# Criss-cross attention on 16 images: values through a ring and back from HBM in two halves, row products between value tiles, half-array products

### Which function is being tuned?

```python
q = einsum('bchw,oc->bohw', x, Wq) + bq      # 64 channels
k = einsum('bchw,oc->bohw', x, Wk) + bk
v = einsum('bchw,oc->bohw', x, Wv) + bv      # 512 channels
e_h = where(eye, -1e30, einsum('bchw,bcgw->bhwg', q, k))   # along the column
e_w = einsum('bchw,bchu->bhwu', q, k)                      # along the row
att = softmax(concatenate([e_h, e_w], axis=3), axis=3)
out = einsum('bcgw,bhwg->bchw', v, att[..., :64]) + einsum('bchu,bhwu->bchw', v, att[..., 64:])
return gamma * out + x                       # x: (16, 512, 64, 64) float32
```

### What does the change do?

Value tiles go through a ring of 16 slots and are written to HBM; `v_cols` reads them back whole, rows 0 and 1 of every four after half of the value tiles, rows 2 and 3 after all. Eight row pairs are applied between value tiles, the eight others after them. Probabilities are no longer block-diagonal: each line is multiplied on 64 partitions, with 64 columns, the two lines of a tile into different PSUM banks. The column pairs of an image carry the first four query and key splits of the next one. The keys of a column similarity come as adjacent pairs. Half of the maxima of |x| move behind the second half of the queries' and keys' units.

```diff
@@ SyncE
-                sp.wait_ge(v_stored, b * (HALF * 32) + HALF * 32)
-                sp.wait_ge(pt_lo, b * len(APPLY) + 2)
-                for what, n in BEHIND_V:
-                    if what == "col":
-                        column_tiles(b, n)
...
+            def columns(m, first, start, n, signal):
+                for r in (first, first + 1):
+                    for k in range(2):
+                        line = v_dram[r, k]
+                        sp.dma_start(
+                            v_cols[m][64 * k + r:64 * k + 64:4].rearrange("p (o e) c n -> p o (e c n)", o=4)[
+                                :, :, 2 * C * start:2 * C * (start + n)],
+                            bass.AP(line.tensor, line.offset + 2 * C * start,
+                                    [[8 * LINE, H // 4], [HALF // 4 * 2 * C, 4], [1, 2 * C * n]])
+                        ).then_inc(cols_loaded[signal], 16)
...
+                    if v == TILES // 2 - 1:
+                        for stored_part in v_stored:
+                            sp.wait_ge(stored_part, b * 128 + 64)
+                        columns(m, 0, 0, 8, 0)
+                for stored_part in v_stored:
+                    sp.wait_ge(stored_part, b * 128 + 128)
+                columns(m, 2, 0, 4, 0)
+                columns(m, 2, 4, 4, 1)
+                if following:
+                    for i in range(UNITS):
+                        sp.wait_ge(out_mm, b * PAIRS + ROW_PAIRS + 2 * i + 2)
+                        load(b + 1, 1 - m, i)
+                sp.wait_ge(added, b * (2 * PAIRS) + 2 * PAIRS)
+                for c in range(CH):
+                    for q in range(4):
+                        store(b, m, c, q)
@@ TensorE
-            return ap(part[:, t:t + 1], [(HALF, 2), (1, 2), (W, H)])
...
+                            keys = [ap(part[:, pair:pair + 1], [(HALF, 2), (W, H), (1, 2)])
+                                    for part in (k_high, k_low)]
...
-                            v_high_part, v_low_part = (v[:, c, P * part:P * part + P] for part in range(2))
-                            p_high, p_low = (pt[:, g % 2, part, k] for part in range(2))
-                            pe.matmul(dst, v_high_part, p_high, start=True, stop=False)
-                            pe.matmul(dst, v_high_part, p_low, start=False, stop=False)
-                            last = pe.matmul(dst, v_low_part, p_high, start=False, stop=True)
...
+                for a, v in enumerate(values_of):
+                    for c in range(CH):
+                        first = 64 * (2 * c + a) if q < ROW_PAIRS else 256 * a + 64 * c
+                        for p_part, v_part in ((0, 0), (1, 0), (0, 1)):
+                            for k in range(2):
+                                line = slice(64 * k, 64 * k + 64)
+                                probabilities = pt[line, g % PT_RING, p_part, P * k4 + 64 * a:P * k4 + 64 * a + 64]
+                                last = pe.matmul(ps[:, out_bank(q) + k, first:first + 64],
+                                                 v[line, c, P * v_part:P * v_part + P], probabilities,
+                                                 start=(p_part == 0 and v_part == 0), stop=(v_part == 1))
+                last.then_inc(out_mm, 1)
...
+                for v in range(TILES):
+                    values(b, v)
+                    if v in SET_AT_TILE:
+                        transposes(b, SET_AT_TILE[v])
+                    if v in EARLY_PAIRS:
+                        apply(b, m, EARLY_PAIRS[v])
+                for q in range(len(EARLY_PAIRS), ROW_PAIRS):
+                    apply(b, m, q)
...
+                for i in range(ROW_PAIRS):
+                    apply(b, m, ROW_PAIRS + i)
+                    if following and i in MORE_QK:
+                        qk_split(b + 1, MORE_QK[i])
+                if following:
+                    for s in range(len(MORE_QK), SPLITS):
+                        qk_split(b + 1, s)
@@ VectorE
+            def units(b, m, first):
                 for i in range(UNITS):
...
+                    split_next(b, m, 2 * i + AHEAD, first)
+                    split_next(b, m, 2 * i + AHEAD + 1, first)
+                    qk_rest(b, m, i)
+                    if i >= UNITS // 2:
+                        largest(b, m, i - UNITS // 2)
```

More of the change, by code:

```diff
@@ L48, in criss_cross, with whole_at @@
     PIX = H * W
-    assert CQ == 64 and H == W == 64 and C == CH * P and bqk.shape[0] == P
+    assert CQ == 64 and H == W == 64 and C == CH * P and B % 2 == 0 and bqk.shape[0] == P
     UNITS = 8
[L51 to L69, removed]
+    U_PIX = 8 * W
+    SPLITS = 2 * UNITS
+    S_PIX = U_PIX // 2
+    TILES = HALF
+    GROUPS = 8
+    SETS = 8
+    ROW_PAIRS = 16
+    PAIRS = 2 * ROW_PAIRS
+    COL_ORDER = [i // 2 + 8 * (i % 2) for i in range(ROW_PAIRS)]
+    I_ORDER = (0, 2, 4, 6, 1, 3, 5, 7)
+    ROW_ORDER = [I_ORDER[i // 2] + 8 * (i % 2) for i in range(ROW_PAIRS)]
+    V_RING = 16
+    V_BANKS = 3
+    PT_RING = 4
+    MORE_QK = {9: 0, 11: 1, 13: 2, 15: 3}
+    LOW_AFTER = {10: 1, 13: 3}
+    AHEAD = 4
     POOL_QK = (0, 2, 5, 8, 11, 14)
[L71 to L74, removed]
     STATS = 12
-    PITCH = W + 2
-    v_dram = nc.dram_tensor("v_dram", (H, PITCH, 2 * C), F16, kind="Internal").ap()
+    LINE = HALF * 2 * C + 2048
+    def whole_at(p):
+        return p + 2 + 2 * (p // 2)
+    EARLY_PAIRS = {13 + 4 * (n // 2) + n % 2: n for n in range(8)}
+    SET_AT_TILE = {11: 0, 19: 1, 28: 2, 29: 3, 30: 4, 31: 5}
+    SET_AT_PAIR = {12: 6, 15: 7}
+    v_dram = nc.dram_tensor("v_dram", (H, 2, LINE), F16, kind="Internal").ap()
     with ExitStack() as ctx:
@@ L85, in sem, with shared @@
             return ctx.enter_context(nc.semaphore(name))
+        def shared(*tensors):
+            made = []
+            for name, shape, dt in tensors[:-1]:
+                with nc.sbuf_tensor(name, shape, dt) as t:
+                    made.append(t)
+            name, shape, dt = tensors[-1]
+            return made + [sb(name, shape, dt)]
         wv_hi = sb("wv_hi", [P, CH, C], F32R)
@@ L243, in by_row, with rows_of @@
[L243 to L250, removed]
-            return ap(part[:, t:t + 1], [(HALF, 2), (1, 2), (W, H)])
[L254 to L259, removed]
+        def rows_of(m, first, n):
+            return xs[m][:, :, first:first + n, :].rearrange("p c h w -> p c (h w)")
@@ new lines, in qk_rows, with v_rows, unit_of, unit_of_q @@
+        def qk_rows(m, s):
+            return rows_of(m, 4 * s, 4)
+        def v_rows(m, j):
+            return ap(xs[m][:, 0, first_row(2 * j), :], [(PIX, CH), (HALF // 2 * W, 2), (1, P)])
+        def unit_of(part, i):
+            return part[:, U_PIX * i:U_PIX * i + U_PIX]
+        def unit_of_q(part, i):
+            a, first = divmod(8 * i, HALF)
+            return ap(part[:, P * first + W * a:P * first + W * a + 1], [(P, 8), (1, W)])
+        def by_row(part):
+            return part.rearrange("p (h w) -> p h w", w=W)
@@ new lines, in qk_slot, with v_slot, by_tile, v_tile @@
+        def qk_slot(s):
+            hi, lo = (split_hi, split_lo) if s % 4 < 2 else (more_hi, more_lo)
+            return hi[:, s % 2], lo[:, s % 2]
+        def v_slot(s):
+            return split_hi[:, s % 2], split_lo[:, s % 2]
+        def by_tile(part):
+            return part.rearrange("p c (e n) -> p c e n", e=2)
+        def v_tile(v):
+            return v_ring[:, v % V_RING]
+        def first_row(v):
+            return HALF * (v // 2 % 2) + HALF // 2 * (v % 2) + 2 * I_ORDER[v // 4]
@@ L269, in pt_bank @@
[L269 to L285, removed]
@@ new lines, in criss_cross, with wait_qk_split, wait_v_split @@
+        N_POOL = len(POOL_QK) + SPLITS
+        N_DVE = SPLITS - len(POOL_QK)
+        def wait_qk_split(eng, b, s):
+            eng.wait_ge(hi_split, b * (2 * SPLITS) + s + 1)
+            n = sum(by_dve(s) == by_dve(i) for i in range(s + 1))
+            if by_dve(s):
+                eng.wait_ge(lo_split, b * N_DVE + n)
+            else:
+                eng.wait_ge(lo_split_pool, b * N_POOL + n)
+        def wait_v_split(eng, b, s):
+            eng.wait_ge(hi_split, b * (2 * SPLITS) + SPLITS + s + 1)
+            eng.wait_ge(lo_split_pool, b * N_POOL + len(POOL_QK) + s + 1)
@@ new lines, in wait_qk_slot, with wait_v_slot, qk_low @@
+        def wait_qk_slot(eng, b, s, first):
+            if s >= 4:
+                eng.wait_ge(qk_mm, b * SPLITS + s - 3)
+            elif not first and s < 2:
+                eng.wait_ge(v_mm, b * TILES - 2 + 2 * s)
+            elif not first:
+                eng.wait_ge(pt_mm, b * SETS)
+        def wait_v_slot(eng, b, s):
+            if s < 2:
+                eng.wait_ge(qk_mm, b * SPLITS + SPLITS - 3 + s)
+            else:
+                eng.wait_ge(v_mm, b * TILES + 2 * s - 2)
+        def qk_low(eng, b, m, s, first):
+            hi, lo = qk_slot(s)
+            eng.wait_ge(hi_split, b * (2 * SPLITS) + s + 1)
+            eng.wait_ge(x_loaded[s // 2], b * 16 + 16)
```

(270 more changed lines are left out.)

469 lines of the change are left out of this document (150 added, 319 removed).

### What did one profiled run look like?

One profiled execution on the slowest core, in us unless ns is written; L12 is line 12 of the kernel. 1 busy time (PEld: TensorE's weight loads), 2 busy tenths in 40 slices (PEclk: granted clock), 3 DMA queues, 4 the chain that ended last, 5 costly groups with the idle time before them and its releaser, 6 DMA issues.

```text
span 3635.1 us, 67569 instructions
## 1 busy us (share of the span) xinstructions
PE 3124.2 (86%) x24064; PEld 2678.0 (74%) x24064; DVE 2283.0 (63%) x2648; ACT 1952.8 (54%) x3347; POOL 1407.7 (39%) x903
## 2 busy tenths in 40 slices
PE   6988989898897988979879798897978979789796
PEld 5777777777777777777767777787777877778776
DVE  5566665766657656576565765657556575565755
ACT  4645556455564555645456454565545645456453
POOL 4434344333344333443334433344333443344432
PEclk9999999999999999999999999999999999999998
DMA  4392653927539275392743927448283482835736
GB/s 142 82 267 88 169 187 86 294 61 183 178 84 290 58 182 177 91 287 62 191 166 91 284 61 209 146 121 256 70 211 132 126 252 70 228 121 134 238 76 203
DMA packets 514379, 577.63 MB, mean 159 GB/s; under 512 B 37344, under 2 KB 431072, under 8 KB 514016
## 3 DMA queue, kind: packets, MB, share of 16 engines
q1 hardware_dynamic: 493536, 539.36, 51.4%
q10 hardware_dynamic: 20480, 33.57, 3.4%
HBM read 270.80 MB, written 268.44 MB: 148 GB/s over the span
## 4 chain that ended last, share of the span: by engine, by line
PE 64%; issue 9%; DMA 9%; DVE 6%; ACT 4%; POOL 4%; ACTq 2%; SPq 1%; DVEq 0%; POOLq 0%
PE ps L413 14%; PE ps L414 14%; PE ps L415 14%; DMA v_ring<-v_dram 8%; PE ps L467 6%; PE ps L468 5%; PE ps L517 4%; PE ps L519 4%; PE ps L518 4%; POOL split_lo L311 3%; DVE xs L756 2%; ACT split_hi L539 2%; ACTq L546 2%; DVE split_lo L311 1%; DVE more_lo L311 1%
## 5 line engine op out<-in xcount | busy, mean ns | idle before, releaser
L311 POOL TENSOR_TENSOR split_lo<-xs,split_hi 128x1024 fp32r<-128x1024 f32 x288 | 743.6, 2584 | 1227.7 <-ACT split_hi L539 958.3
L413 PE MATMUL ps<-wv_hi,split_hi 128*128 128x512 f32 x2048 | 829.2, 405 | 104.4 <-POOL split_lo L311 104.4
L706 DVE SCALAR_TENSOR_TENSOR v_rows<-ps,v_mul,v_rows 128x512 f16<-128x512 f32 x512 | 376.6, 748 | 723.9 <-ACT v_rows L598 721.9
L415 PE MATMUL ps<-wv_hi,split_lo 128*128 128x512 f32 x2048 | 825.9, 403 | 0.0
L414 PE MATMUL ps<-wv_lo,split_hi 128*128 128x512 f32 x2048 | 823.3, 402 | 0.0
L598 ACT ACTIVATE v_rows<-ps,v_mul 128x512 f16<-128x512 f32 x512 | 346.0, 682 | 543.6 <-PE ps L415 542.3
L539 ACT ACTIVATE split_hi<-xs 128x1024 fp32r<-128x1024 f32 x368 | 385.7, 1052 | 387.3 <-PE ps L415 296.0
L413 PEld LDWEIGHTS ps<-wv_hi,split_hi 128*128 128x128 f32 x2048 | 396.1, 193 | 211.9 <-issue 106.2
L517 PE MATMUL ps<-pt,v_ring 128*128 128x128 f16 x2048 | 383.2, 229 | 193.3 <-DMA v_ring<-v_dram 171.3
L766 DVE SCALAR_TENSOR_TENSOR xs<-ps,out_mul,xs 128x512 f32<-128x512 f32 x512 | 369.2, 775 | 256.6 <-PE ps L519 256.1
L414 PEld LDWEIGHTS ps<-wv_lo,split_hi 128*128 128x128 f32 x2048 | 395.6, 193 | 95.6
(11 more groups left out here) (91 smaller groups left out, 6220.8 us busy)
## 6 DMA issues: line engine op xcount, KB each, us to landing
xs<-x_dram SPq DMA_DIRECT2D x256, 512.0 KB, 8.4
v_dram<-v_rows SPq DMA_DIRECT2D x1024, 128.0 KB, 2.4
v_ring<-v_dram SPq DMA_DIRECT2D x512, 256.0 KB, 6.4
out_dram<-xs SPq DMA_DIRECT2D x256, 512.0 KB, 6.5
k_high<-k_high ACTq DMA_DIRECT2D x128, 128.0 KB, 2.6
k_low<-k_low ACTq DMA_DIRECT2D x128, 128.0 KB, 3.0
wv_t_sb<-wv_t_dram SPq DMA_DIRECT2D x1, 1024.0 KB, 6.8
wv_sb<-wv_dram SPq DMA_DIRECT2D x1, 1024.0 KB, 9.5
```

The lines of the kernel that those rows point to most:

```text
L311: eng.tensor_tensor(by_row(slot("lo", s)), x_tiles(m, rows_of(s)), by_row(slot("hi", s)).bitcast(F32), ALU.subtract).then_inc(lo_split_poo ...
L413: pe.matmul(dst, lh, rh, start=(c == 0), stop=False)
L415: last = pe.matmul(dst, ll, rh, start=False, stop=(c == CH - 1))
L706: dve.scalar_tensor_tensor(out=v_tile(m, t)[:, :, P:2 * P], in0=v_bank(t), scalar=v_mul[:, 0:1], in1=v_tile(m, t)[:, :, 0:P], op0=ALU.mult ...
```

### How fast was the old version?

| What | us |
|---|---|
| Median of 3 runs | 3631.11 (3626.29 to 3643.89) |
| Profiled execution | 3636.92, its span 3635.1 |
| TensorE matmuls busy | 3124.2 (86%) |
| VectorE busy | 2283.0 (63%) |
| ScalarE busy | 1952.8 (54%) |
| GpSimd busy | 1407.7 (39%) |
| DMA | 577.63 MB, 159 GB/s mean |

### What was expected?

Bounds: TensorE for values, VectorE for remaining pairs, queries and keys. Stages summed to 200 us per image; sixteen images plus some 60 us gave about 3260, put at 3290 us because more stages share one engine; range 3110 to 3560.

### What happened to the run time?

Change in run time: +3.3%.

The changed kernel takes 3755.7 us in the median (3750.49 to 3765.95, 4 runs); the kernel before took 3637.5 us beside it. The ratio is 1.0327, 95% interval 1.0282 to 1.0372. The profiled execution took 3755.14 us, its span is 3753.3 us.

What follows compares the result with a forecast made beforehand.

Steps and rivals of the forecast that it cites:

- 48 half-array matmuls take no longer than two adds: Assumption for the row and column pairs left after the value stage: VectorE's two adds of 0.77 us each bound a pair.
- The sum: Forecast per image: 85 us values, 16 early pairs, 4 softmax delay, 37 pairs, 2 waits, 39 queries and keys, 17 similarities: 200 us.
- 25 us an image: Column products to the last add: forecast stage time, with 16 column pairs bound by VectorE's adds.
- The wait for the columns: Before the column products: waiting for columns read back from HBM, 19.9 us in two images before, largely goes; 2 us of waits left.
- Queries, keys and similarities: Behind the last add to the end of the column similarities: 39 us of queries and keys plus about 17 of similarities per image.
- The 39 us of queries and keys: Behind the last add: VectorE's splits, differences and maxima, estimated 34 us, plus first eviction's wait for a store, estimated 5 us.
- a gain from adjacent keys: Column similarities, 64 matmuls per image at 465 ns before: with two keys adjacent in memory, similarities were counted at 12 to 20 us.
- Values and row products: Value stage with eight row pairs between its tiles and the row pairs after it: forecast 117 us per image.
- The range: Forecast of the whole kernel's time: 3110 to 3560 us around 3290 us; chance 0.16 of slower by over 0.5%.
- slow half-array matmuls: Strongest way to be slower: half-array matmuls don't run side by side, a pair takes 2.7 instead of 1.55 us, ending near 3800 us.

### Why was the prediction wrong?

The forecast was 3290 us, about 10% faster; the kernel took 3755.7 us, 3.3% more than before. The main cause of the slowdown is TensorE's stops for instructions in the column stage: half-array products put the same columns into twice as many matmuls, and TensorE stopped 57 times for 0.6 to 5.8 us, and each stop ended 1.2 to 1.7 us after a 16 KB packet of instructions had come. With the column products alone put on the full array (which leaves the two lines of a tile summed) the kernel took 3684.4 us, and the 137.8 us of such gaps were gone. The second cause is GpSimd's order behind the last add: it reordered queries, which waits for stores, ahead of low parts of x that TensorE needed. With that moved behind two more of these parts alone, the kernel took 3716.0 us. With both (and the maxima moved, which alone gave 5 us) it took 3647.0 us, 0.4% over the kernel before. So the two explain 2.85 of the 3.27 points of the slowdown. They don't explain the missing gain: of the 466 us between forecast and measurement they took back some 105.

- **"48 half-array matmuls take no longer than two adds": the step that failed.** The sum bound the column stage by VectorE's adds, 25 us an image, and had no term for the supply of instructions. The array does its part. Where nothing stops it, the two matmuls of a line pair start 3 ns apart and the next two 26 ns later, against 56 ns for one full matmul before; a pair of tiles takes 0.7 us, two adds 1.5 us. The Trainium skill, page "TensorE: Matmul & The Clock Gate", section "The mechanism" of Part 3, says that matmuls on different row groups overlap, with starts about 4 ns apart; the trace agrees (3 ns). But a step counted in columns leaves out the instructions. The column stage took 37.4 us, 8.6 us of it in these stops; on the full array, without them, it took 31.7. The rest of the difference to 25 us was taken apart by no run. It holds the query and key splits that were moved into this stage, which the sum had taken from another stage without adding them here. The Trainium skill, page "Runtime: NRT & Kernel Launch", "Instruction fetch mechanics", calls the cost of passing a 16 KiB block mostly hidden; the measurement decides here: 0.6 to 5.8 us for each of the 57 stops, while the queues carry x and the columns.
- **The wait for the columns, put at 2 us, was 5.9.** The columns moved at 213 to 242 GB/s while the DMA engines were busy all the time, the loads of x at up to 388 and the stores at 417. The Trainium skill, page "SBUF — State Buffer", "Door 1: The DMA port swizzle", makes a transfer's rate depend on how many of 16 ports its partitions reach; by its formula, a transfer of every fourth partition of one half reaches eight. No run here changed the partitions of `v_cols`, so this stays open. The kernel before, whose reads filled one half of the partitions without a stride, moved 242 to 251 GB/s, so the rate itself is hardly new. Reading the second half earlier didn't help: with both halves read at half of the value tiles the kernel took 3813.7 us, since the stores of value tiles then wait.
- **Queries, keys and similarities, put at 56 us, took 69.** The mis-sized term is the similarities. The 39 us of queries and keys were met: 37.6 us passed from the last add to the first row similarity. But row and column similarities, put at 17 us together, took 12 and 18. The sum counted on the column part alone, and on a gain from adjacent keys that didn't come; the row part took 9.2 us before already. TensorE waited there for ScalarE's copies 54.7 us in all, against 12.6 before, and no run took this away. The 39 us were met in part by luck. They hold 9 us of VectorE's maxima, but moving the maxima behind this work gave only 5 us in the whole run, and in the image looked at VectorE idled for 9 us of the time, behind ScalarE. Held up were the first eviction, which waits for a store (8.6 us of TensorE's time in that image), and GpSimd's next low part of x, behind a wait of 19 us for more stores. TensorE idles there, and the mean granted clock up to the first column similarity fell from 0.98 to 0.81.
- **Values and row products were right** (117 forecast, 121.9 measured), but the kernel before took 118.1 us for them: hiding eight row pairs saved some 12 us of adds (an estimate, 8 times 1.55), and the stage took over two value tiles, the eight pairs' matmuls and more transposes. The sum of new stages was never set against the old ones one by one, which would have shown that all of the gain had to come from stages with new waits.
- **The range** named slow half-array matmuls as the way to be slower, by the array, at 2.7 us a pair; it was the supply of instructions. The 2.7 us need 56 ns for each of 48 matmuls, the time of a full one with 128 columns; at the 26 ns seen here between one line pair and the next, 48 one after the other would take 1.25 us (an estimate), less than two adds. And 37 us in each of sixteen images, added to 3290, would have ended near 3880 us, not 3800.

Left open: with both causes gone the kernel is still 0.4% slower than before. TensorE's largest waits there are those behind the first eviction (201.7 us in all) and for the columns (72.0 us); the first was taken away by no run, the second only moved. Another 27.9 us are stops before the row pairs, which kept the half array.

### What carries over to other kernels?

When matmuls are made smaller, count instructions, not only columns. Here 128 matmuls with their loads were one 16 KB block, which the array can work off in 1.9 us (64 pairs of 29 ns); while the DMA queues were full, the next block came later than that 57 times, and the fetch set the pace. Before an in-order engine is given a wait for a store, look at what stands behind it in its order. And set a forecast's stages against the old ones one by one: work that leaves one stage must show up in another.

### What did the runs show of the hardware?

At its stops TensorE resumed 1.41 us (median) after the end of an instruction packet, while the packet itself took about 1.1 us; so a block costs some 2.5 us where it isn't fetched ahead (an estimate, the sum of the two). The longest stop, 5.8 us, had a packet that started 3.0 us after TensorE had run dry. The half arrays did run side by side, at 29 ns for two matmuls of 64 columns against 56 ns for one of 128. The granted clock of the column stage was 0.75 in the mean with the stops, much of it at the level of 1.2 GHz, and 0.93 on the full array without them. Keys that lie as adjacent pairs were read no faster by the column similarities than single ones (467 against 465 ns).
